# The norm vectors spread from a cleared 128-partition tile behind the filler matmuls, and eight weights laid out by partition on the host

**Profiler page.** How to read it: one execution, slowest core, us unless ns; L and a number is a source line. 1 busy time by engine, 2 the same in 40 slices (tenths; PEclk the granted TensorE clock), 3 DMA queues, 4 the chain that set the end, 5 groups by cost and what they waited for, 6 DMA issues and landing times.

```text
span 202.0 us, 2821 instructions; the slowest of 8 cores (200.5 to 202.0 us)
## 1 busy us (share of the span) xinstructions
PE 188.6 (93%) x1027; PEld 157.4 (78%) x1027; DVE 141.6 (70%) x282; ACT 114.7 (57%) x187; POOL 78.4 (39%) x62
## 2 busy tenths in 40 slices
PE   4999999999899999999999999899999999999930
PEld 2576987998788899878999889677788777788930
DVE  1037999579757998995938733678897865566653
ACT  2175638866964300725789956747877739712320
POOL 3400868389972569400110000806687500011221
PEclk9999999999999999999999999999999999999995
DMA  6899999000059849999200000000000000001111
GB/s 156 216 339 302 305 329 318 33 5 0 0 105 185 128 114 216 218 185 329 90 0 5 0 0 0 0 3 0 2 2 3 0 0 0 0 3 52 52 52 54
DMA packets 12196, 19.20 MB, mean 95 GB/s; under 512 B 2643, under 2 KB 4883, under 8 KB 12182
## 3 DMA queue, kind: packets, MB, share of 16 engines
q1 hardware_dynamic: 11936, 18.88, 35.8%
q10 hardware_dynamic: 150, 0.11, 0.4%
q0 software_dynamic: 96, 0.03, 0.1%
HBM read 17.93 MB, written 1.05 MB: 94 GB/s over the span
## 4 chain that ended last, share of the span: by engine, by line
PE 89%; DVE 3%; ACT 2%; DMA 2%; issue 2%; POOLq 0%; POOL 0%; DVEq 0%
PE bank L830 34%; PE bank L820 22%; PE bank L1018 11%; PE bank L981 6%; PE bank L961 3%; PE bank L925 3%; DMA tab<-in_tab_dram 2%; PE bank L1025 2%; PE bank L974 2%; PE bank L883 2%; PE bank L1031 1%; PE bank L848 1%; PE bank L838 1%; PE bank L1006 1%; DVE eh L1532 1%
## 5 line engine op out<-in xcount | busy, mean ns | idle before, releaser
L437 POOL TENSOR_TENSOR dec_lo<-dec_raw,dec_hi 128x2048 fp32r<-128x2048 f32 x2 | 9.2, 4608 | 31.1 <-DVE act L1257 23.4
L1018 PE MATMUL bank<-gT,enc_hi 128*128 128x256 f32 (+1 forms) x104 | 18.7, 310 | 0.3 <-ACT gT L530 0.3
L428 POOL TENSOR_TENSOR rstd<-var,mhalf 128x1 f32<-128x1 f32 x8 | 4.4, 551 | 33.7 <-DVE var L1568 33.7
L1018 PEld LDWEIGHTS bank<-gT,enc_hi 128*128 128x128 f32 x104 | 14.9, 191 | 1.4 <-DVE x L1410 0.6
L1257 DVE TENSOR_TENSOR act<-sig,act 128x512 fp32r<-128x512 f32 (+1 forms) x11 | 7.1, 642 | 11.5 <-ACT sig L718 11.4
L830 PE MATMUL bank<-k,e1b 128*128 128x512 f32 (+1 forms) x36 | 13.4, 380 | 0.5 <-DVE k L1495 0.5
L1532 DVE SCALAR_TENSOR_TENSOR eh<-bank,eh 128x512 fp32r<-128x512 f32 x16 | 10.7, 685 | 3.5 <-ACT eh L746 3.4
L830 PE MATMUL bank<-k,e1a 128*128 128x512 f32 (+1 forms) x36 | 12.9, 368 | 0.0
L1532 DVE SCALAR_TENSOR_TENSOR act<-bank,act 128x512 fp32r<-128x512 f32 x16 | 11.0, 690 | 2.4 <-ACT act L746 2.3
L530 ACT ACTIVATE oN<-bank 128x512 fp32r<-128x512 f32 x4 | 2.4, 599 | 17.5 <-PE bank L974 17.5
L746 ACT ACTIVATE eh<-bank 128x512 fp32r<-128x512 f32 x16 | 9.5, 600 | 4.7 <-PE bank L830 4.7
(11 more groups left out here) (239 smaller groups left out, 539.9 us busy)
## 6 DMA issues: line engine op xcount, KB each, us to landing
enc_raw<-in_L_ffn_enc_w_dram SPq DMA_DIRECT2D x2, 1024.0 KB, 10.1
e1a_raw<-in_L_ffn_e_w_dram SPq DMA_DIRECT2D x2, 1024.0 KB, 12.5
dec_raw<-in_L_ffn_dec_w_dram SPq DMA_DIRECT2D x2, 1024.0 KB, 17.1
cin<-in_ctx_dram SPq DMA_DIRECT2D x2, 512.0 KB, 11.2
wk_raw<-in_L_xattn_wk_dram SPq DMA_DIRECT2D x1, 1024.0 KB, 12.0
wv_raw<-in_L_xattn_wv_dram SPq DMA_DIRECT2D x1, 1024.0 KB, 15.1
wq_raw<-in_L_xattn_wq_dram SPq DMA_DIRECT2D x1, 1024.0 KB, 16.3
wo_raw<-in_L_xattn_wo_dram SPq DMA_DIRECT2D x1, 1024.0 KB, 16.3
```

Source lines behind the costliest of these rows:

```text
L437: nc.gpsimd.tensor_tensor(lo, raw, hi, ALU.subtract).then_inc(s["pool_lo"], 1)
L1018: mm = nc.tensor.matmul(enc_bank(k, tokens)[:, tokens], enc[i][:, c, here], gT[:, j, c, tokens], start=(i, j, c) == (0, 0, 0), stop=j == 1 ...
```

**Old kernel.**

| | us |
|---|---|
| median of 3 runs | 203.36 (203.34 to 204.09) |
| the profiled execution | 203.8 |
| its span on the slowest core | 202.0 (cores: 200.5 to 202.0) |
| TensorE busy | 188.6 (93%) |
| VectorE busy | 141.6 (70%) |
| ScalarE busy | 114.7 (57%) |
| GpSimd busy | 78.4 (39%) |
| chain that ended last | PE 89%, DVE 3%, ACT 2%, DMA 2% |
| DMA | 12196 packets, 19.20 MB; 12182 of them under 8 KB |

**Task.**

```python
def reference(x, ctx_1024, ...):          # x, ctx: (16, 256, 512) float32
    # 1. state-space layer, post-norm
    xp = x @ Wp + bp                                   # 512 -> 128
    h = associative_scan(lam * h_prev + xp * B_param)  # along the 256 tokens
    z = y(h, C_param) @ Wo + bo + x
    a = (z - mean(z)) / sqrt(var(z) + 1e-5) * ln_gamma + ln_beta
    x = layernorm(x + a)
    # 2. cross attention by autocorrelation (rfft, top 5 lags, softmax), 16 heads
    Q, K, V = x @ wq, ctx @ wk, ctx @ wv
    corr = irfft(rfft(Q) * conj(rfft(K)))
    x = layernorm(x + mixed(V, top_k(corr, 5)) @ wo)
    # 3. gated feed-forward: encoder, router, top 2 of 8 experts, decoder
    s = sigmoid(x @ enc_w + enc_b); c = s @ s2c_w + s2c_b
    m = moe(c); r = sigmoid(m @ c2s_w + c2s_b)
    f = layernorm(sigmoid(r @ dec_w + dec_b)) * ln_g + ln_b
    return layernorm(x + f)
```

**Change tried.** The beta and gamma row is loaded by the sync queue behind Wp instead of by ScalarE, and so are the two bias rows; GpSimd clears the whole of `ln_row` (128 x 1024) and the lower half of `bo_raw` first, and the queue waits for both. The spread multiplies all 128 rows of `one_rows` by all 128 rows of `ln_row`. On TensorE both spreads move behind the transposes and the fillers, and on ScalarE the two copies move behind the rounding of Wp and x. On the host, eight weights are reordered from (rows, columns) to (partition, chunk, columns), so that what one partition reads is one piece of 2 KB (Wp, s2c), 8 KB (wq, wk, wv, wo), and, of enc and dec, which are each loaded in two halves, 8 KB.

```diff
--- before.py
+++ after.py
@@ -88,6 +88,11 @@
     TAB[_name] = slice(TAB_COLS, TAB_COLS + _width)
     TAB_COLS += _width
 M_R, M_B2, M_PICK, M_B1 = slice(0, P + NE), slice(160, 160 + MOE), slice(232, 232 + NE), slice(256, 256 + P)
+
+
+def by_partition(w):
+
+    return w.reshape(-1, P, w.shape[-1]).transpose(1, 0, 2)
 
 
 def packed(a):
@@ -232,7 +237,7 @@
             "x_in0 x_in0_last x_in1 c_in0 c_in1 wp_in w2_in dft_in wk_in wv_in idft_in wq_in wo_in tab_in bo_in ln_in cdiag_in ffn_small_in ffn_ln_in "
             "enc0_in enc1_in s2c_in e1a_in e1b_in bias_in e2_in c2s_in dec0_in dec1_in stored "
 
-            "bo_cleared ln_made ln_kept ones zero_rows ct_zero cleared half_set rows_hi rows_lo lam0 w2_made w_hi w_lo pool_lo b1_lo prep_hi prep_lo dve_step mv var rstd mv2 var2 rstd2 "
+            "row_cleared ln_made ln_kept ones zero_rows ct_zero cleared half_set rows_hi rows_lo lam0 w2_made w_hi w_lo pool_lo b1_lo prep_hi prep_lo dve_step mv var rstd mv2 var2 rstd2 "
 
             "xT_made xT_hi xT_lo cT_made cT_hi cT_lo xp_made u h h_hi h_lo out_made xb z zg neg r_nmr x1 "
             "ctx_hi ctx_lo x1_hi x1_lo dk_made fxk_hi fxk_lo fk_made kr kim krx0 "
@@ -243,7 +248,6 @@
             "lg_made gap wt cb combT_made ct_hi ct_lo bias_made acc0 bc_made bcs e1_made eh_hi eh_lo e2_made part_e acc "
             "ms_hi ms_lo c2s_made rt_hi rt rt_lo dec_made xb2 y half_read nmr2 done done_last").split()}
 
-        dram3 = lambda w: w.rearrange("(c p) n -> p c n", p=P)
         flat = lambda ap: ap.rearrange("p a b -> p (a b)")
 
 
@@ -317,8 +321,8 @@
         xv = t["x"].rearrange("b (t p) n -> b p t n", p=P)
         cv = t["ctx_1024"].rearrange("b (t p) n -> b p t n", p=P)
         ov = out_dram.rearrange("b (t p) n -> (b t) p n", p=P)
-        s2cd, e2d = dram3(t["L0_ffn_s2c_w"]), t["L0_ffn_e_w2"].rearrange("e (q p) d -> p (e q) d", p=P)
-        encd, decd = dram3(t["L0_ffn_enc_w"]), dram3(t["L0_ffn_dec_w"])
+        s2cd, e2d = t["L0_ffn_s2c_w"], t["L0_ffn_e_w2"].rearrange("e (q p) d -> p (e q) d", p=P)
+        encd, decd = t["L0_ffn_enc_w"], t["L0_ffn_dec_w"]
         e1d = t["L0_ffn_e_w1"].rearrange("e d h -> d e h")
         experts = lambda ap: ap.rearrange("p (e h) -> p e h", e=NE)
 
@@ -345,18 +349,22 @@
             def _(sp):
                 sp.dma_start(xin[0][:, 0], xv[0][:, 0]).then_inc(s["x_in0"], 16)
                 sp.dma_start(xin[0][:, 1], xv[0][:, 1]).then_inc(s["x_in0_last"], 16)
-                sp.dma_start(wp_raw, dram3(t["L0_attn_Wp"])).then_inc(s["wp_in"], 16)
+                sp.dma_start(wp_raw, t["L0_attn_Wp"]).then_inc(s["wp_in"], 16)
+                sp.wait_ge(s["row_cleared"], 2)
+                sp.dma_start(ln_row[0:1, :], t["attn_ln"].partition_broadcast(1)).then_inc(s["ln_in"], 16)
+                for i, row in enumerate((0, 32)):
+                    sp.dma_start(bo_raw[row:row + 1, :], t["bo_rows"][i:i + 1]).then_inc(s["bo_in"], 16)
                 sp.dma_start(c_diag, t["c_diag"]).then_inc(s["cdiag_in"], 16)
                 sp.dma_start(w2_raw, t["L0_attn_Wo"]).then_inc(s["w2_in"], 16)
                 sp.dma_start(cin[0], cv[0]).then_inc(s["c_in0"], 16)
                 sp.dma_start(flat(dft_raw), t["dft"]).then_inc(s["dft_in"], 16)
                 sp.dma_start(xin[1], xv[1]).then_inc(s["x_in1"], 16)
-                sp.dma_start(wk_raw, dram3(t["L0_xattn_wk"])).then_inc(s["wk_in"], 16)
-                sp.dma_start(wv_raw, dram3(t["L0_xattn_wv"])).then_inc(s["wv_in"], 16)
+                sp.dma_start(wk_raw, t["L0_xattn_wk"]).then_inc(s["wk_in"], 16)
+                sp.dma_start(wv_raw, t["L0_xattn_wv"]).then_inc(s["wv_in"], 16)
                 sp.dma_start(cin[1], cv[1]).then_inc(s["c_in1"], 16)
-                sp.dma_start(wq_raw, dram3(t["L0_xattn_wq"])).then_inc(s["wq_in"], 16)
+                sp.dma_start(wq_raw, t["L0_xattn_wq"]).then_inc(s["wq_in"], 16)
                 sp.dma_start(idft, t["idft"]).then_inc(s["idft_in"], 16)
-                sp.dma_start(wo_raw, dram3(t["L0_xattn_wo"])).then_inc(s["wo_in"], 16)
+                sp.dma_start(wo_raw, t["L0_xattn_wo"]).then_inc(s["wo_in"], 16)
                 sp.dma_start(mats_raw, t["mats"]).then_inc(s["ffn_small_in"], 16)
                 sp.dma_start(rows_raw, t["bias_rows"]).then_inc(s["ffn_small_in"], 16)
 
@@ -400,7 +408,8 @@
 
             @block.gpsimd
             def _(pool):
-                nc.gpsimd.memset(bo_raw[lower, :], 0.0).then_inc(s["bo_cleared"], 1)
+                nc.gpsimd.memset(ln_row, 0.0).then_inc(s["row_cleared"], 1)
+                nc.gpsimd.memset(bo_raw[lower, :], 0.0).then_inc(s["row_cleared"], 1)
                 nc.gpsimd.memset(mhalf[:, :], -0.5).then_inc(s["half_set"], 1)
                 pool.wait_ge(s["half_set"], 1)
                 for i, ap in enumerate((decb, b2, pick)):
@@ -521,10 +530,6 @@
             @block.scalar
             def _(act):
                 act.dma_start(tab[:, :], t["tab"]).then_inc(s["tab_in"], 16)
-                act.dma_start(ln_row[0:1, :], t["attn_ln"].partition_broadcast(1)).then_inc(s["ln_in"], 16)
-                act.wait_ge(s["bo_cleared"], 1)
-                for i, row in enumerate((0, 32)):
-                    act.dma_start(bo_raw[row:row + 1, :], t["bo_rows"][i:i + 1]).then_inc(s["bo_in"], 16)
 
                 def rounded(dst, src, done):
                     nc.scalar.activation(dst, src, ACT.Copy).then_inc(done, 1)
@@ -654,12 +659,11 @@
                 nc.scalar.activation(loaded[:, 0:1], loaded[:, 2:3], ACT.Sigmoid)
                 act.wait_ge(s["tab_in"], 16)
                 nc.scalar.activation(kept[:, :], decay, ACT.Sigmoid).then_inc(s["lam0"], 1)
+                weight("wp")
+                x_rounded(0)
                 for i, (row, bk) in enumerate(((beta, 6), (gamma, 1))):
                     act.wait_ge(s["ln_made"], i + 1)
                     rounded(row, bank[bk][:, :], s["ln_kept"])
-                weight("wp")
-                x_rounded(0)
-
                 act.wait_ge(s["bo_in"], 32)
                 rounded(bo_rows[lower, :], bo_raw[lower, :], s["rows_hi"])
                 context_rounded(0)
@@ -1022,7 +1026,7 @@
 
                 def row_spread(bk, cols):
 
-                    nc.tensor.matmul(bank[bk][:, :], one_rows[0:1, :].bitcast(F32), ln_row[0:1, cols], start=True, stop=True).then_inc(s["ln_made"], 1)
+                    nc.tensor.matmul(bank[bk][:, :], one_rows[:, :].bitcast(F32), ln_row[:, cols], start=True, stop=True).then_inc(s["ln_made"], 1)
 
                 enc = (enc_hi, enc_lo)
                 def warmed(n):
@@ -1034,11 +1038,11 @@
                 pe.wait_ge(s["ones"], 2)
                 warmed(WARM[0])
                 pe.wait_ge(s["tab_in"], 16)
+                first_transposed()
+                warmed(WARM[1])
                 pe.wait_ge(s["ln_in"], 16)
                 row_spread(6, slice(D, 2 * D))
-                first_transposed()
                 row_spread(1, slice(0, D))
-                warmed(WARM[1])
                 ssm_in(0)
 
                 pe.wait_ge(s["ln_kept"], 2)
@@ -1611,6 +1615,8 @@
 _WHOLE = ["L0_attn_Wp", "L0_attn_Wo"] + ["L0_xattn_" + n for n in "wq wk wv wo".split()] \
     + ["L0_ffn_" + n for n in "enc_w s2c_w e_w1 e_w2 c2s_w dec_w".split()]
 
+_ROWS = ["L0_attn_Wp"] + ["L0_xattn_" + n for n in "wq wk wv wo".split()] + ["L0_ffn_" + n for n in "enc_w s2c_w dec_w".split()]
+
 
 def kernel(**inputs):
 
@@ -1622,7 +1628,8 @@
     nc = _bacc.Bacc("TRN2", target_bir_lowering=False, num_devices=NCORES)
     arrays = {name: _np.asarray(a) for name, a in inputs.items()}
     forward, inverse = spectral_tables()
-    repeated = {"dft": forward, "idft": inverse, **packed(arrays), **{name: arrays[name] for name in _WHOLE}}
+    repeated = {"dft": forward, "idft": inverse, **packed(arrays), **{name: arrays[name] for name in _WHOLE},
+                **{name: by_partition(arrays[name]) for name in _ROWS}}
     aps = {}
     per_core = [{} for _ in range(NCORES)]
     for name, a in [("x", arrays["x"]), ("ctx_1024", arrays["ctx_1024"]), *repeated.items()]:
```

**Estimate beforehand.** TensorE was taken to bound the opening; no column is removed, but earlier full speed saves 3.1 us, or some 1.2 us if late. Taken at 2.5 us, nearly all reaching the end: 200.9 us, range 199.8 to 203.0.

**Effect.** Change in run time: -1.4%.

| | before | after |
|---|---|---|
| median us | 203.43 (203.34 to 204.09, 4 runs) | 200.91 (200.61 to 201.28, 4 runs) |
| ratio to before | | 0.9863, 95% interval 0.9841 to 0.9884 |
| profiled execution | 203.8 | 200.89 |
| its span, slowest core | 202.0 (core 5) | 199.1 (core 6) |
| first context transform starts, slowest core | 21.43 us | 18.56 us |

The account below looks back on a forecast made before the run.

Parts of the forecast that it names:

- Two speeds, read from durations where the column of the granted clock says 1.00: TensorE's opening: equal instructions show 1.2 and 2.4 GHz, the slow level lasting until the combined weight product.
- Full speed near 9.5 us, minus 3.1 us, or near 12.5 us, minus 1.2 us; taken at 2.5 us: TensorE's opening: full speed after transposes and fillers makes spreads 2.2 instead of 4.1 us, projection 1.4 instead of 2.6.
- the two cases: TensorE's opening: full speed near 9.5 us, saving 3.1 us, or only about 12.5 us, saving some 1.2 us.
- the late case: TensorE's opening: full speed comes only about 12.5 us, leaving some 1.2 us of gain.
- Spreads that fill 128 rows, behind transposes and fillers: TensorE's opening: the spreads, one row deep before, fill 128 rows and stand later; at equal speed the sum is zero.
- The norm row lands ahead of its use: Sync queue: row issued near 2.5 us, 5.7 us to land, there near 8.2 us, ahead of the spreads.
- Nearly all of it reaches the end: After the opening: nearly all of the 2.5 us gain reaches the end, as TensorE stays bound behind it.
- Later loads and longer pieces, nothing for either: Loads behind the norm row: issued some 1.5 us later, longer pieces may bring big weights sooner; nothing counted for either.

**Why the prediction was right.**

The main cause: TensorE comes to its higher speed sooner. Before, on the slowest core, it ran everything up to the end of the first state projection at the lower one; after, it reached the higher one within the two spreads of the norm vectors, near 10.5 us by an estimate from their length (2.68 us, for 4.07 us at the lower speed and 1.88 at the higher). On the chain of waits the spreads took 4.07 us and take 2.68, and the projection took 2.56 and takes 1.44: 2.5 us of the 2.9 us that the profiled span lost. The kernel went from 203.43 to 200.91 us.

- *Two speeds, read from durations where the column of the granted clock says 1.00.* Right. In the timeline before, the same twelve matmuls of a projection took 2.76 us in the opening and 1.60 us for the second sequence, and the eight transposes 1.97 us early and 1.04 us late. The levels are 1.2 and 2.4 GHz. The Trainium skill, TensorE: Matmul & The Clock Gate, section "What's actually happening", says that the lower level is the default and that activity releases the engine from it. The trace agrees in that on every core of every profiled execution the first fillers ran at the lower speed. But a busy TensorE wasn't enough in these runs: with one-row spreads behind the fillers it had no idle gap, and one core of the eight still came to full speed only near 17 us (weight product 1.91 us, for 1.02 at full speed).
- *Full speed near 9.5 us, minus 3.1 us, or near 12.5 us, minus 1.2 us; taken at 2.5 us.* The terms held, the 2.5 us was partly luck: the mean of the two cases is 2.15 us, and by the forecast's own times the late case gives some 1.75 us, as the end of the spreads would already be fast in it. On the slowest core the rise fell inside the spreads, which began at 9.03 us, so that they took 2.68 us, between the 2.2 and the 4.1 us of the two cases (at full speed throughout they took 1.88 to 1.98 us on other cores, less than the 2.2). The spreads gave 1.39 us and the projection 1.12, in sum 2.5. On other cores it came earlier, on two of them already in the transposes, where the fillers took 1.40 us instead of 2.5.
- *Spreads that fill 128 rows, behind transposes and fillers.* Right as a pair. The runs separate what the prediction took together. With the new order but one-row spreads the median core was nearly as fast (198.7 us, against 197.7 with the change and 201.1 before), but in eight of ten runs some core took 201 us or more, and the kernel took 204.03 us, 0.997 of before. In the profiled one of them the slowest core came to full speed late (its projection took 2.93 us), and five others lost it again. With deep spreads in the old place full speed came early as well, but the row was awaited in front of them, and the projection behind them waited for Wp: 203.29 us (0.999) with the row issued at 2.17 us, 202.71 us (0.992) with it issued earlier. Only the runs with both the depth and the later place reached 0.986 to 0.990. The later place does two things, and no run separates them: it hides the row's landing (waits of up to 2.8 us in the old place), and on ScalarE it puts the copies of beta and gamma behind the rounding of Wp, for which the projection had waited 0.5 to 0.9 us.
- *The norm row lands ahead of its use.* Right: issued at 2.17 us, behind transposes and fillers, it was awaited on no core. In the old place, issued by ScalarE at the same 2.17 us, it was awaited 1.1 to 2.8 us.
- *Nearly all of it reaches the end.* Right: from the first context transform (the product of the context with the table `dft`) to the end it took 180.6 us before and 180.5 after. But that TensorE stays the bound behind it missed in one place. Behind the projection VectorE now sets the pace for 2.7 us on the slowest core, with the scan's input, the scan and two rests, and TensorE waits 0.29 us. It cost nothing only because that way is as long as the way over TensorE was, 2.9 us; the other seven cores had the same wait of 0.29 us before, so it could have been foreseen.
- *Later loads and longer pieces, nothing for either.* Right on the slowest core. There the seven loads behind the norm row were issued 0.8 to 1.0 us later, less than the 1.5 us forecast, and those from the second context on earlier than before. Two early cores did wait for the second x, 0.87 and 1.33 us; they had the time. The layout alone measured 0.9999 of before (0.9978 to 1.0019). In the company of the other parts it may be worth up to 0.4 per cent (0.986 with it, 0.990 without, intervals overlapping), which isn't settled.

**What to carry to other kernels.**

In the first microseconds judge TensorE by the durations of equal instructions, early against late: the column of the granted clock said 1.00 throughout here, while the same matmuls took 2.76 and 1.60 us. Look at how many rows each instruction fills, and not only whether the engine is busy. A broadcast by a matmul one row deep costs as much time as one 128 rows deep and can cost the clock of all that follows; clear the tile and use all rows, and put it behind work whose data come first, so that the clearing and the load are hidden. On eight cores look at the slowest of every run: one row deep, the median core was only 1 us behind the change (198.7 against 197.7 us), and the kernel's time was that of before.

**What the runs showed of the hardware.**

- At the lower speed a spread one row deep takes 2.07 us, one 128 rows deep 2.05 us; at the higher speed the pair takes 1.98 us one row deep and 1.88 to 1.98 us 128 rows deep. The Trainium skill, TensorE: Matmul & The Clock Gate, section "Why this matters for your kernels", says that a matmul over 32 rows takes the same time as one over 128; these runs agree, down to one row.
- Full speed can be lost while TensorE has no idle gap: with two one-row spreads (1.98 us for both) in between, a core that had come to full speed within its fillers took 1.91 us for a weight product that takes 1.02 us at full speed. Five of eight cores showed it in one execution; with spreads 128 rows deep in the same place none did.
- With the weights in longer pieces the sync queue is held less, also by loads whose own pieces are the same. On the slowest cores before and after, the issue of wq, 1 MB, took 2.17 us with pieces of 2 KB and 0.58 us with pieces of 8 KB, that of wv 1.49 and 0.54 us; but that of the table `idft`, which didn't change, also fell, from 2.66 to 0.71 us (0.43 us with the layout alone). So it goes with what is queued ahead, and not with the pieces of one load. The issue of wo came at 9.10 instead of 14.06 us. It landed only 1.5 us sooner for that (28.9 for 30.4 us), as the transfer took 19.8 instead of 16.3 us.
- A row of 4 KB issued after 0.9 MB of other loads on the two queues (table, x and Wp) lands late and unevenly: in the old place and issued a microsecond later than before, at 2.17 us, it was awaited 1.1 to 2.8 us, differently on each core.
